# Two tiles of 64 rows instead of four of 32 for the value mix of the first attention

**Profiler page.** The page is one execution under the profiler, slowest core; times in us unless marked ns, Lnnn a source line. Parts: engine busy times, 40 slices in busy tenths (PEclk is TensorE's granted clock), DMA queues, the critical chain, the costliest instruction groups (busy, mean ns, idle before and its releaser), DMA issues. The chain is left out here.

```text
span 988.9 us, 29317 instructions
## 1 busy us (share of the span) xinstructions
PE 758.2 (77%) x11771; PEld 547.3 (55%) x11771; DVE 565.1 (57%) x1347; ACT 430.7 (44%) x1114; POOL 283.8 (29%) x367
## 2 busy tenths in 40 slices
PE   0499989798997989898239999625878798777643
PEld 0278867677786868686127677413444454434332
DVE  3278565656565575686623323315557887797653
ACT  0166536454544546354012323124776675545210
POOL 0211111020111111104630000153678676454420
PEclk9899979889897989798559999856898998989765
DMA  7271101001010101001164423124222211200000
GB/s 222 49 256 12 19 8 18 11 13 14 8 19 7 16 8 19 9 9 30 50 168 90 117 69 107 35 53 110 76 76 75 68 31 54 65 6 7 6 11 5
DMA packets 113565, 50.04 MB, mean 51 GB/s; under 512 B 77380, under 2 KB 107076, under 8 KB 112708
## 3 DMA queue, kind: packets, MB, share of 16 engines
q1 hardware_dynamic: 102764, 38.69, 16.3%
q10 hardware_dynamic: 8624, 5.33, 1.8%
q0 software_dynamic: 2048, 4.20, 1.5%
HBM read 34.52 MB, written 13.66 MB: 49 GB/s over the span
## 5 line engine op out<-in xcount | busy, mean ns | idle before, releaser
L717 ACT ACTIVATE probs<-bank,negmax 128x256 f32<-128x256 f32 x256 | 118.7, 472 | 81.6 <-DVE negmax L800 74.7
L1858 DVE TENSOR_REDUCE L_negmax<-bank 128x2 f32<-128x512 f32 x128 | 87.8, 691 | 69.3 <-PE bank L1468 67.1
L561 PE MATMUL bank<-VT,pT 128*32 128x64 f32 (+1 forms) x7168 | 124.4, 218 | 3.0 <-DVE om L808 2.6
L724 ACT ACTIVATE pT<-bank 128x512 f32<-128x512 f32 x128 | 76.5, 598 | 103.1 <-PE bank L538 103.0
L561 PEld LDWEIGHTS bank<-VT,pT 128*32 128x32 f32 x7168 | 106.3, 114 | 26.7 <-issue 25.4
L800 DVE TENSOR_REDUCE negmax<-bank 128x2 f32<-128x512 f32 x128 | 87.5, 684 | 49.0 <-PE bank L528 48.5
L1651 POOL TENSOR_TENSOR L_pT_masked<-L_pT,causal 128x512 f32<-128x512 f32 x64 | 84.9, 1329 | 52.3 <-ACT L_pT L1770 52.3
L528 PE MATMUL bank<-EK,Qr 128*128 128x128 f32 (+1 forms) x512 | 93.6, 330 | 0.0
L528 PEld LDWEIGHTS bank<-EK,Qr 128*128 128x128 f32 x512 | 77.4, 205 | 23.4 <-issue 23.4
L522 PE MATMUL bank<-keys,Qc 64*128 64x256 f32 x512 | 79.2, 432 | 13.6 <-DMA Qr<-queries_dram 7.7
L538 PE MATMUL bank<-ident,probs 128*128 128x128 f32 x512 | 84.2, 290 | 4.2 <-ACT pT L724 4.2
(11 more groups left out here) (238 smaller groups left out, 1260.3 us busy)
## 6 DMA issues: line engine op xcount, KB each, us to landing
Q<-qk_parts_dram SPq DMA_DIRECT2D x16, 288.0 KB
K<-qk_parts_dram SPq DMA_DIRECT2D x48, 96.0 KB
G<-mod_rows_dram SPq DMA_DIRECT2D x2, 2048.0 KB, 11.1
W_sb<-in_W12T SPq DMA_DIRECT2D x8, 512.0 KB, 4.5
Qr<-queries_dram SPq DMA_DIRECT2D x240, 4.0 KB
qk_parts_dram<-qk_parts SPq DMA_DIRECT2D x8, 384.0 KB, 2.7
expert_in<-zeros SPq DMA_DIRECT2D x8, 320.0 KB, 14.7
xe<-expert_in SPq DMA_DIRECT2D x8, 320.0 KB, 3.2
```

The costliest lines, as they stand in the source:

```text
L561: mm = pe.matmul(O_bank[u % 2][rows, jj * P + at:jj * P + at + (QT * DH if at else 64)], pT[:, u % 2, jj, c, rows], vals, start=(n == 0 an ...
L717: a = act.activation(probs[:, u % 4, jj, :], S_bank[u % 4][:, jj * S:(jj + 1) * S], ACT.Exp, bias=negmax[:, u % 4, jj:jj + 1], accum_out=s ...
L724: act.activation(pT[:, u % 2, :, :, :], PT_bank[:].rearrange("p (j c n) -> p j c n", j=2, c=2), ACT.Identity).then_inc(pT_ready, 1)
L1858: dve.tensor_reduce(negmax[:, i // MG % 2, :, i % MG], S_bank[i % NS][:].rearrange("p (c n) -> p c n", c=TB), AX.X, ALU.max, negate=True). ...
```

**Starting point.**

- time, median of 3 runs: 990.96 us (988.14 to 992.35)
- the profiled execution: 990.71 us, span 988.9 us
- busy in the whole span: PE 758.2 (77%), DVE 565.1 (57%), ACT 430.7 (44%), POOL 283.8 us (29%)
- busy between 200 and 300 us: PE 91.41, DVE 62.97, ACT 51.27, POOL 15.85 us of 100
- granted TensorE clock: 0.95 at 25 to 100 us, 0.90 at 100 to 200, 0.94 at 200 to 300, 0.90 at 300 to 450

**Computes.**

```python
rk = embK[idx]; rv = embV[idx]          # idx = clip(k - q, -64, 64) + 64
logits = einsum('bhqd,bhkd->bhqk', q, k) + einsum('bhqd,qkd->bhqk', q, rk)
w = softmax(logits, axis=-1)
out = einsum('bhqk,bhkd->bhqd', w, v) + einsum('bhqk,qkd->bhqd', w, rv)
```

**Change tried.**

`NQ` becomes 2, so a tile has 64 rows (8 queries by 8 heads), and `QT*DH` becomes 64. Value columns and shifted columns are then both 64 wide, and one matmul reads both through an access pattern of two runs of 64 whose distance is computed. The mask `pick` and the buffer `om`, which are sized by `QT`, grow from 192 to 256 elements for each partition and unit.

```diff
-NQ = 4
+NQ = 2
 QT = QB // NQ
 RT = P // NQ
...
                         for part in range(NQ):
                             rows = slice(RT * part, RT * part + RT)
                             rv_at = RV_AT + c * RV_LEN + (NJ - 1 - j) * QB * DH + QT * DH * (NQ - 1 - part)
-                            pairs = [(VF if far else V)[:, par, c, 64 * s:64 * s + 64]]
-                            if not far:
-                                pairs.append(VT[:, rv_at:rv_at + QT * DH])
-                            for vals, at in zip(pairs, (0, 64)):
-                                mm = pe.matmul(O_bank[u % 2][rows, jj * P + at:jj * P + at + (QT * DH if at else 64)],
-                                               pT[:, u % 2, jj, c, rows], vals,
-                                               start=(n == 0 and at == 0), stop=(n == 1), skip_group_check=True)
+                            out = O_bank[u % 2][rows, jj * P:jj * P + 64 + (0 if far else 64)]
+                            if far:
+                                vals = VF[:, par, c, 64 * s:64 * s + 64]
+                            else:
+                                v_at = V_AT + (par * TB + c) * P + 64 * s
+                                vals = bass.AP(VT, v_at, [[VT_LEN, P], [rv_at - v_at, 2], [1, 64]])
+                                out = out.rearrange("p (k d) -> p k d", k=2)
+                            mm = pe.matmul(out, pT[:, u % 2, jj, c, rows], vals,
+                                           start=(n == 0), stop=(n == 1), skip_group_check=True)
                 mm.then_inc(pv_done, 1)
```

**Outcome.** Slower: a run takes 0.69% more time than it did.

| | before | after |
|---|---|---|
| time, median of 7 runs | 991.77 us (988.14 to 992.89) | 997.79 us (993.58 to 1003.75) |
| the profiled execution | 990.71 us, span 988.9 us | 1000.29 us, span 998.5 us |
| busy in the whole span | PE 758.2, DVE 565.1 us | PE 769.6, DVE 584.8 us |

The ratio is 1.0069, with a 95% interval of 1.005 to 1.0088: slower by about 6 us, or 0.7%. The profiled execution of after is 2.5 us above its median, which is to be kept in mind where the two traces are set side by side.

The account below looks back on a forecast made before the run. The prediction took TensorE to set the pace: about 16 us from its longer mix plus 2 us of waits for VectorE made 18 us, giving 1009 us, range 998 to 1022, with slower at 0.80.

Parts of the forecast that it names:

- the loss from TensorE's mix: Probabilities-times-values multiplication on TensorE: mean 0.12 us more over 128 units, 15 us, about 16 with part at a lower clock.
- the term that had been put at 2 us: Behind the routing steps, TensorE waits for VectorE's longer mask and sum: 2 us counted of 26 us, the rest mostly hidden.
- TensorE sets the pace: Where the change acts, TensorE is busy 91.4 of 100 us; the mix lost only 3.0 us to waits, 2.6 for the mask.
- The mix grows by 0.13 to 0.19 us in a full unit and by 0.05 to 0.12 us in one with far halves: TensorE's mix: full unit from 0.93 to about 1.06 to 1.12 us, far one from 0.80 to about 0.85 to 0.92.
- The score matmuls that served as a likeness: Line 522, two tiles of 64 with 512 columns on each, few instructions: held TensorE 1.06 us, taken for the new full unit.
- The price of 2.0 ns for a column: TensorE's mix: full unit 0.93 us and far one 0.80 us, so 64 columns were put at 0.13 us, 2.0 ns each.
- VectorE's work grows by 0.2 us a unit: VectorE's mask and sum, 0.354 and 0.503 us, grow by a third: 26 us in all, mostly hidden in some 37% slack.
- The strongest way to the other side: TensorE's mix: fewer instructions keep the full unit at 0.93 us, far one about 0.73, time near 986 us; faster given 0.08.

**Why the direction was right and the size was not.**

The main cause of the measured 6 us is VectorE's mask and sum, which grew from 192 to 256 elements with the tile, and not TensorE's longer mix (the multiplication of the turned probabilities with the values: 64 full units, and 64 shorter ones in which half of the keys are far and need no shifted values). The four corners show it, as medians in us:

| | mask of 192 | mask of 256 |
|---|---|---|
| four tiles, two matmuls each | 991.45 (before) | 995.49 |
| two tiles, one matmul each | 989.42 | 997.79 (the change) |

The larger mask alone, on the kernel before, gave a ratio of 1.0043 (1.0029 to 1.0057). The new tiles and the merged matmul with the mask kept small, which leaves out half of the shifted values and so tells only a time, gave 0.9975 (0.9959 to 0.9992). Along a row the mask costs 4.0 and 8.4 us; down a column the tiles change the time by -2.0 and +2.3 us. The -2.0 us need not be a gain of the tiles: the ten runs of that corner had a granted clock of 0.872 in the mean, those of before 0.867, and the four of the ten whose clock lay within the range of before (0.861 to 0.872) have a median of 991.1 us. Against these four, the mask costs 6.7 us with two tiles.

The direction was therefore right by luck. The prediction had the loss from TensorE's mix, 16 us of 18; with that mix in place and the mask kept small, the kernel was no slower than before. The loss came by the term that had been put at 2 us.

The steps of the prediction:

- *TensorE sets the pace, since it is busy 91% and the mix hardly waits, so the question is how long the mix holds it.* This is the step that failed. It looked at the wait ahead of the mix, 3.0 us in all, and not at TensorE's other waits. In the six middle batches (of eight) of the kernel before, TensorE waited 33.3 us of 324.62, and 20.1 us of that at one place, where the routing step needs rows that VectorE normalises. Elsewhere it waited 13.2 us; but at that place VectorE ends the wait, so that added TensorE time can be taken out of its waits and added VectorE time can go into them. With the tiles and the merged matmul alone, TensorE was busy for 4.9 us more in six batches and waited for 4.5 us less. With the mask alone, it was busy as before and waited for 4.0 us more. TensorE's time is not free for all that: merging the two matmuls of a tile on the kernel before took 15 us from the mix and 10 us from the kernel, splitting the merged one of the change cost the mix 11.5 us and the kernel 6.8, and three matmuls in a tile in place of two, on the kernel before, cost 71 and 47 us.
- *The mix grows by 0.13 to 0.19 us in a full unit and by 0.05 to 0.12 us in one with far halves, 15 us in all.* It grew by 0.09 and 0.02 us, 7 us in all at full clock. The score matmuls that served as a likeness, at 1.06 us, were close (1.02 us), but a margin was put on top of them where there was none. The price of 2.0 ns for a column was a misreading: the two kinds of unit that gave it, 0.93 and 0.80 us, differ by 16 instructions as well as by 64 columns. With as many instructions in both kinds, 64 columns took 0.11 us with four tiles (0.80 and 0.69 us) and 0.10 us with two (1.02 and 0.82 us, for 128), and not 0.13.
- *VectorE's work grows by 0.2 us a unit, 26 us, and most of it hides.* It grew by 0.185 us, 24 us, and most of it did hide. But 2 us were put down for what does not hide, and with the mask alone the kernel lost 4.0 us. The Trainium skill, "TensorEngine Tiling (Array Packing)", section "PSUM Bottleneck", warns that tiling speeds TensorE up but not the emptying of PSUM. The trace agrees on the emptying, which the new tiles made longer: VectorE's masked read of the bank went from 0.354 to 0.422 us. It does not show the other half, as TensorE's mix was not sped up (0.93 to 1.02 us).
- *The strongest way to the other side: issuing fewer instructions gives the time back.* The mechanism exists, but its size was too small to win here. With the new tiles and two matmuls in place of one, the full unit took 1.13 us and the other 0.89 us; merging them is worth 0.11 and 0.07 us. With as many instructions in a tile as before, the added columns cost 0.20 us in the full unit (0.93 to 1.13 us); merging took back a little over half of that, to 1.02 us and not to 0.93.

The sum of 18 us was thus too large by the mix, of which about half was never there and the rest did not reach the end, and too small by the mask; 997.79 lies just under the range of 998 to 1022.

What stays open: why the mask costs 4.0 us with four tiles and 6.7 to 8.4 us with two. In the profiles, one execution of each kernel, the mask lengthened TensorE's waits in six batches by about as much with either, 4.0 us with four tiles and 3.8 us with two. With two tiles TensorE was besides busy 3.9 us longer (296.25 to 300.14 us) with the same matmuls, at a mean granted clock of 0.90 in place of 0.92. The time of the change varies from 993.58 to 1003.75 us between its runs and its granted clock from 0.859 to 0.871, so that a part of it may be the clock; no run separated that. Nor is it shown why the 7 us of the change's own mix went into the waits, when some two thirds of the time that the other edits added to the mix or took from it reached the end.

**What to carry to other kernels.**

When a tile's size is changed, follow what else is sized by it, and price the engine that empties the bank along with the one that fills it. A busy share of 91% does not make an engine the one that sets the end: add up all its waits in a stretch of whole batches, see which engine ends them, and expect time added to the busy engine to come partly out of those waits. The half of this change that paid can be had alone: merging two matmuls at the old tile size took a full unit of the mix from 0.93 to 0.80 us and the kernel from 991.45 to 981.29 us, though with stand-in columns for the values, so a layout that puts the true ones side by side was not tried.

**What the runs showed of the hardware.**

The mix's time beyond its columns rises with the number of instructions in each tile, with four tiles and with two, but not at one price. At equal columns, going from 16 to 8 instructions in each tile saved 0.13 us with four tiles (0.93 to 0.80 us) and 0.11 us with two (1.13 to 1.02 us): 14 to 16 ns each. In the units with far halves, going from 12 to 8 saved 0.11 and 0.07 us: 18 to 28 ns each. Splitting further, into matmuls of 32 columns throughout, cost 0.72 us in a full unit (24 instructions a tile in place of 16), 90 ns for each one added, and 0.39 us in the other (20 in place of 12), 49 ns. The Trainium skill, "TensorEngine Tiling (Array Packing)", section "Instruction Overhead", gives about 60 cycles of overhead for each matmul. That would be 25 ns at the full 2.4 GHz, an estimate from that page. For each instruction of the profile, the measured prices lie on both sides of it; each float32 matmul is two of these, and for a matmul all of them lie above it.

The clock fell behind TensorE's waits. Before the change, TensorE waited 3.3 to 3.5 us in each of the six batches for the routing's input, and in the 3 us behind each of these waits the granted clock was 0.50 to 0.58, at or near its lower level of 1.2 GHz. Around one of them it was 0.62 in the 9 us from 247 to 256 us, and 0.99 in the 44 us that followed; in the mean of the six batches it was 0.91. With three matmuls in a tile in place of two, the wait for the routing's input was 1.2 to 2.1 us, and the clock stayed at 1.00 (2.4 GHz) in the 3 us behind each. There it was 0.50 behind two other waits, of 4.8 and 5.0 us, and 0.98 in the mean.
